# Audio tower on eight cores: values products by two chunks of keys, maxima masked in place, seven probability tiles

## The chip, the cores and the metric

The kernel runs on one Trainium2 chip, on 8 cores at once, one launch. Each core computes one of eight samples by itself; nothing is exchanged between cores. The time is device microseconds of the slowest core. Before the change it is 314.34 us, the median of 3 runs (313.51 to 321.17).

The engines of a core: PE is TensorE (matrix products, with PEld for its weight loads), DVE is VectorE, ACT is ScalarE, POOL is GpSimd, and SP is SyncE, which here only issues DMAs. Matrix products write to PSUM, of which the kernel uses eight banks.

## What is computed

Each sample `x` is 128 channels by 750 tokens. The width is 256, with 16 heads of 16. Cut to what matters:

```python
h = ewma_both_ways(x).T @ W.T + b                       # token step, 750 x 256
h = h + attn0(norm(h))      # causal, scores / sqrt(256), softmax, values, @ Wo
h = h + experts(norm(h))    # top-1 of 8: xhat = norm, gelu((xhat*s+b) @ w1 + b1) @ w2 + b2
h = h + attn1(norm(h))      # rotary positions, causal, scores / sqrt(16), softmax, @ Wo.T
h = h + int8_product(norm(h), rhs)   # rows of lhs and columns of rhs rounded to 8 bits
```

with `norm` the mean and variance of a row (eps 1e-5) and the scores of each attention masked above the diagonal.

## The kernel before

The 750 tokens are 6 blocks of 125 (`TB`), or 3 parts of 250 (`TP`, `NP = 3`, two blocks each). Heads go in 4 groups of 4 (`GH`). Queries and keys are split in three 16-bit pieces and lie spread over 96 partitions (`qp`, `kp`), so that one product of 16-bit numbers gives a score of full width; three more rows of `qp` carry minus the row's maximum, so that the exponential needs no further operation.

The whole kernel is a list of named steps with dependencies (`all_steps`), and a planner (`program`) that places them. It knows for each step how long it takes on each engine (`WORK`), how long a transfer takes (`MOVE`), a priority (`FIRST`) and an earliest time (`FROM`), and it makes one list of steps per engine (`ORDER`). On the chip each engine walks its list in order (`walk`); semaphores say when a step's inputs are there. So the numbers in those tables decide the order of the instructions and nothing else.

The steps the change touches:

- `max` (L834 on TensorE, L1394 and L1397 on VectorE): the scores once for their row maxima. Blocks at the diagonal are masked by one VectorE pass that adds `causal` to the bank, keeps the maximum, and writes the masked scores, which nobody reads, to the tile `aside` in 16 bits. 128 passes in all; a small instruction reads each one's accumulated maximum. A round of maxima is split in three pieces (L1415 to L1422).
- `shift` (L847 on TensorE, a copy to `mt` on ScalarE, and a DMA L1125 from `mt` into the rows of `qp`, on ScalarE's queue): puts the maxima into the query rows.
- `scores` (L865 on TensorE, two banks `st`) and their exponential (L1134 on ScalarE) into one of the `RING = 5` tiles `probs`; blocks at the diagonal are masked on GpSimd (L1271). A chunk is a block of keys for one part of queries and one group of heads.
- `values` (L883): the product of one chunk's `probs` with the values `va`, added up in the bank `acc`; a step for each chunk, 96 steps of four products, each shown as two records. It waits for the exponential or the mask of its chunk.
- `sums` (L1079, `os<-acc`), `turn` (L894), `ao` (L754), `wo` (L762): the division, transposition and output product of the attention.
- `stats` on VectorE, `root` on GpSimd (L1257 to L1262, which makes `rstd` and `offset` = minus mean times `rstd`), and `apply` on ScalarE (L1086, two blocks a part).
- `w1` (L933, L934) with its gelu (L1157), and `w2` (L944): the experts. ScalarE holds one set of functions at a time; a change between gelu and exp shows as an `ACT_TABLE_LOAD`.
- `qk0` (L1035), `copies`, `mid0`, `low0`, `pack` (L1050): the first part's queries and keys, split on chip, the others by `qk`, `mid`, `low` and a way through DRAM (`out` L717 and `strips` L728 on SP). `loads` (L708 on SP) are seven loads of weights for the later layers, issued behind the last of layer 0's strips.
- The last two blocks' own steps (L993 to L1027), with `ffn` (L1523 on VectorE) of the part before among them.

## Time and profile before

| | |
|---|---|
| median of 3 runs | 314.34 us (313.51 to 321.17) |
| profiled execution | 314.82 us, span 313.1 us of its slowest core, core 7 |
| spans of the 8 cores | 305.4 us (core 6) to 313.1 us (core 7) |
| mean granted TensorE clock | 0.955 (core 6) to 0.922 (core 7) of full speed |
| idle time of TensorE on core 7 | 313.1 - 269.4 = 43.7 us |

The page of the profile is of core 7. A row of a timeline gives the start, the length, the engine, the line, the operation with output and inputs, how many instructions it joins, and in brackets how long the engine was idle ahead of it and what released it. Rows joined under one count overlap a little with their neighbours, as products are pipelined. The DMA queue of an engine is shown as SPq or ACTq, with the time that its instruction took to issue; the landing is seen at whoever waits for it.

### The profile page before, as it was taken

How to read it: one execution, taken by the hardware profiler on the slowest of the kernel's cores; microseconds unless marked ns; L12 is line 12 of the kernel's file. 1: busy time of each engine (PE TensorE's matmuls, PEld its weight loads, DVE VectorE, ACT ScalarE, POOL GpSimd, SP SyncE). 2: the span in 40 equal slices, each digit the busy share in tenths (PEclk: the TensorE clock that was granted, in tenths of full speed). 3: DMA queues.
4: the chain of work that ended last, by engine and by line, in shares of the span. 5: the costliest groups of instructions: out<-in, count | busy, mean ns of one | idle time of the engine just before them, and what ended most of it. 6: DMA issues, size and time to landing. Idle time of an engine off the chain costs nothing. (4 is left out here: it accounts for less than half of the span.)

```text
span 313.1 us, 6206 instructions; the slowest of 8 cores (305.4 to 313.1 us)
## 1 busy us (share of the span) xinstructions
PE 269.4 (86%) x2246; PEld 183.8 (59%) x2246; DVE 211.9 (68%) x661; ACT 184.7 (59%) x331; POOL 65.1 (21%) x137
## 2 busy tenths in 40 slices
PE   2959999939999999989789879869998999999842
PEld 1728987527566748666555467755674755665321
DVE  5526677955457999764118669266994989995575
ACT  8786758404446657693874254355566477666710
POOL 9450003301112316200301021024111131100320
PEclk9996999955579999999999979998999999999995
DMA  6000495890000000000000676100037000010011
GB/s 166 34 0 0 136 241 113 209 303 2 1 2 3 2 1 3 3 1 3 0 0 16 164 215 166 35 2 2 0 121 183 0 3 1 3 36 2 2 33 33
DMA packets 13740, 17.51 MB, mean 56 GB/s; under 512 B 2080, under 2 KB 11534, under 8 KB 13710
## 3 DMA queue, kind: packets, MB, share of 16 engines
q1 hardware_dynamic: 13188, 16.99, 19.8%
q8 instruction: 18, 0.29, 0.4%
q10 hardware_dynamic: 522, 0.12, 0.2%
q14 instruction: 12, 0.10, 0.1%
HBM read 12.38 MB, written 4.61 MB: 54 GB/s over the span
## 5 line engine op out<-in xcount | busy, mean ns | idle before, releaser
L1134 ACT ACTIVATE probs<-st 125x500 f32<-125x500 f32 x168 | 91.9, 585 | 56.1 <-PE st L865 55.0
L1394 DVE CUSTOM_DVE_ANT_0 aside<-bank,causal 125x500 bf16<-125x500 f32 (+1 forms) x128 | 74.6, 608 | 14.5 <-PE bank L834 13.5
L865 PE MATMUL st<-qp,kp 99*125 99x250 bf16 (+1 forms) x384 | 63.8, 277 | 9.2 <-ACT probs L1134 5.3
L834 PE MATMUL bank<-kp,qp 96*125 96x250 bf16 (+1 forms) x384 | 70.7, 281 | 0.5 <-DVE mx L1394 0.2
L1271 POOL TENSOR_SCALAR_AFFINE_SELECT probs<-probs 125x500 f32<-125x500 f32 x48 | 30.4, 637 | 174.2 <-ACT probs L1134 174.1
L834 PEld LDWEIGHTS bank<-kp,qp 96*125 96x125 bf16 x384 | 46.4, 146 | 21.1 <-issue 12.0
L883 PE MATMUL acc<-probs,va 125*17 125x250 f32 (+1 forms) x768 | 55.2, 369 | 0.8 <-POOL probs L1271 0.3
L865 PEld LDWEIGHTS st<-qp,kp 99*125 99x125 bf16 x384 | 41.6, 145 | 24.1 <-ACT probs L1134 17.0
L1397 DVE TENSOR_REDUCE mx<-bank 125x1 f32<-125x250 f32 (+2 forms) x88 | 41.4, 482 | 13.6 <-PE bank L838 8.7
L1356 DVE TENSOR_TENSOR res<-bank,res 125x256 f32<-125x256 f32 x20 | 8.5, 423 | 36.8 <-PE bank L945 21.5
L1079 ACT ACTIVATE xt<-bank 128x500 f32<-128x500 f32 (+4 forms) x24 | 12.9, 537 | 17.8 <-PE bank L1020 8.0
L883 PEld LDWEIGHTS acc<-probs,va 125*17 125x17 f32 x768 | 13.8, 96 | 15.9 <-issue 10.2
L774 PE MATMUL bank<-w_first,hidden 128*125 128x256 f32 x24 | 8.2, 523 | 6.2 <-DVE hidden L1305 6.2
L944 PE MATMUL bank<-w,hidden 128*125 128x256 f32 x48 | 11.7, 387 | 2.1 <-ACT hidden L1157 2.1
L1086 ACT ACTIVATE xn<-res,offset,rstd 125x256 f32<-125x256 f32 x22 | 11.9, 591 | 2.2 <-POOL offset L1262 2.2
L1079 ACT ACTIVATE os<-acc 128x250 f32<-128x250 f32 x24 | 9.1, 381 | 6.8 <-PE acc L883 5.0
L1257 POOL TENSOR_SCALAR veps<-mv 125x2 f32<-125x2 f32 x14 | 3.1, 224 | 47.2 <-DVE mv L1351 46.7
L1079 ACT ACTIVATE parts<-bank 128x500 bf16<-128x500 f32 x10 | 5.7, 586 | 11.4 <-PE bank L799 9.1
L933 PE MATMUL bank<-xt,w 128*128 128x250 f32 x48 | 12.0, 380 | 0.0
L762 PE MATMUL bank<-w_o,xt 128*125 128x256 f32 x40 | 11.7, 418 | 0.1
L944 PEld LDWEIGHTS bank<-w,hidden 128*125 128x125 f32 x48 | 8.5, 187 | 4.5 <-issue 3.3
L952 PE MATMUL bank<-w_qkv,xt 128*125 128x512 f32 x24 | 10.9, 598 | 0.0
(170 smaller groups left out, 381.8 us busy)
## 6 DMA issues: line engine op xcount, KB each, us to landing
qp<-spread SPq DMA_DIRECT2D x30, 125.0 KB, 3.1
kp<-spread SPq DMA_DIRECT2D x30, 125.0 KB, 3.4
spread<-parts SPq DMA_DIRECT2D x8, 375.0 KB, 4.0
w<-in_w SPq DMA_DIRECT2D x2, 512.0 KB, 8.8
w_qvk<-in_wqvk SPq DMA_DIRECT2D x1, 768.0 KB, 8.2
w_qkv<-in_wqkv SPq DMA_DIRECT2D x1, 768.0 KB, 9.8
spread<-parts SPq DMA_DIRECT2D x6, 125.0 KB, 2.4
w_o<-in_wo SPq DMA_DIRECT2D x2, 256.0 KB, 8.3
```

Source lines behind the costliest of these rows:

```text
L762: last = mm(o[0:TB, 0:D], xt[:, c, t * TB:(t + 1) * TB], weights[:, c], start=(c == 0), stop=(c == KC - 1))
L834: last = mm(o[0:TB, j * n + k:j * n + k + w], qp[0:KROWS, p, h0 + j, i % BP * TB:(i % BP + 1) * TB], kp[layer][0:KROWS, (k0 + k) // TP, h0 ...
L865: last = mm(st[n % SBANKS][0:TB, j * nq:(j + 1) * nq], kp[layer][:, kb // BP, h, kb % BP * TB:(kb % BP + 1) * TB], qp[:, p, h, TP - nq:TP] ...
L883: last = mm(acc[32 * j:32 * j + DH + 1, a % ABANKS, TP - nq:TP], va[layer][:, kb, g * GH + j, :], probs[:, n % RING, j * nq:(j + 1) * nq], ...
L933: mm(to, w_1[:, k, m * 128:(m + 1) * 128], xt[:, k, tokens(p)], start=(k == 0), stop=False)
L944: mm(o[0:TB, 0:D], ghid[p % 2][:, m, j * TB:(j + 1) * TB], w_2[:, m, :], start=(m == 0), stop=False)
L1079: return nc.scalar.activation(o, i, ACT.Copy)
L1086: last = nc.scalar.activation(dst[:, t, :], src[:, t, :], ACT.Identity, bias=offset[:, t:t + 1], scale=rstd[:, t:t + 1])
L1134: nc.scalar.activation(probs[:, chunk % RING, half * 500:(half + 1) * 500], st[n % SBANKS][0:TB, 0:500], ACT.Exp, scale=scale).then_inc(s_ ...
L1271: g.affine_select(out=o, in_=o, compare_op=ALU.is_ge, fill=0.0, base=0, pattern=[[0, GH], [1, TB]], channel_multiplier=-1).then_inc(s_mask ...
L1394: ins = v.tensor_tensor_reduce(masked[:, (layer * NUNITS + FIRST_UNIT[r] + u) % ASIDE, 0:n], o[0:TB, 0:n], causal[:, T - n:T], 1.0, NEG, A ...
L1397: ins = v.tensor_reduce(to, o[0:TB, 0:nh * n].rearrange("p (h t) -> p h t", h=nh), AX.X, ALU.max)
```

## The change

- `RING` goes from 5 to 7 tiles of probabilities. The tiles have 128 partitions now, and the token weights and the token bias lie in tile 6 at first, which the first exponentials don't use.
- A `values` step takes two chunks: it waits for both, then multiplies both. 96 steps become 48, of the same products.
- The masked maximum writes its 32-bit result into the bank it reads; `aside` goes, and `causal` is cut to 500 columns.
- Six of the 14 normalisations (`BY_VECTOR`) are applied on VectorE with mean and `rstd`, and `root` leaves out its two `offset` operations there. `ones` is set by VectorE in `rhs`. The semaphores of norms are one per part.
- `qk0`: two copies on ScalarE that write two places each, smaller copies on GpSimd, two subtractions on VectorE.
- `loads` is two steps, which SP walks one behind the other.
- `WORK`, `MOVE`, `LINE`, `FIRST`, `FROM` and a few dependencies of the planner have other numbers, so the order is another one.

```diff
-RING = 5
+RING = 7
-ASIDE = MBANKS + 1
+BY_VECTOR = {(0, 0), (0, 1), (0, 2), (1, 0), (2, 0), (3, 0)}
...
-FIRST = {("ao", 0): 17, ("ao", 1): -101, ("apply", 0): 14, ("max", 0): 2, ("max", 1): -13, ("out", 0): 17,
+FIRST = {("ao", 0): 203, ("ao", 1): 32, ("apply", 0): 91, ("copies", 0): -303, ("max", 0): 136, ("max", 1): -30,
...
-            def values(s, layer, p, g, k):
+            def values(s, layer, p, g, pair):
+
+                for k in (2 * pair, 2 * pair + 1):
+                    await_probs(layer, p, g, k)
+                for k in (2 * pair, 2 * pair + 1):
+                    sum_values(layer, p, g, k)
...
+            def apply(s, n, p):
+
+                src, dst = (xn, xh) if n == 2 else (res, xn)
+                dve.wait_ge(s_rstd[n][p], 1)
+                for t in blocks_of(p):
+                    last = v.tensor_scalar(dst[:, t, :], src[:, t, :], mv[:, t, 0:1], rstd[:, t:t + 1], ALU.subtract, ALU.mult)
+                last.then_inc(s_norm[n][p], 1)
...
-                    ins = v.tensor_tensor_reduce(masked[:, (layer * NUNITS + FIRST_UNIT[r] + u) % ASIDE, 0:n], o[0:TB, 0:n], causal[:, T - n:T], 1.0,
+                    ins = v.tensor_tensor_reduce(o[0:TB, 0:n], o[0:TB, 0:n], causal[:, SPLIT * TB - n:SPLIT * TB], 1.0,
                                                  NEG, ALU.add, ALU.max, to)
...
-                copy(grown[:, :, t, :, :, 2], o[0:TB, :].rearrange("p (w h d) -> p w h d", w=2, h=H)).then_inc(s_high0, 1)
+                exact = o[0:TB, :].rearrange("p (w h d) -> p w h d", w=2, h=H).unsqueeze(4)
+                copy(grown[:, 0, t, :, :, 0:2], exact[:, 0].broadcast_to([TB, H, DH, 2]))
+                copy(grown[:, 1, t, :, :, 2:4], exact[:, 1].broadcast_to([TB, H, DH, 2])).then_inc(s_high0, 1)
...
-                                       ("w2", w_2[:].rearrange("p c n -> p (c n)"), w2_in),
-                                       ("rhs", rhs_t[:].rearrange("p c n -> p (c n)"), rhs_in),
+                                       ("w2", w_2[:].rearrange("p c n -> p (c n)"), w2_in)):
+                    sp.dma_start(dst, src).then_inc(s_load[name], 16)
+
+            def loads2(s):
+                for name, dst, src in (("rhs", rhs_t[:].rearrange("p c n -> p (c n)"), rhs_in),
```

What the new order does is seen at three places. The first is TensorE behind the `shift` of round 2, the last round of maxima ahead of part 1 of layer 0's attention: its rows go to `qp` by DMA, and the first product that reads them is the `scores` step `st<-qp,kp 125x250 x4` in both pieces. Before (L834 is `max`, L754 is `ao`):

```order
L834 MATMUL bank<-kp,qp 125x250
L834 MATMUL bank<-kp,qp 125x125
L754 MATMUL bank<-w_first,xh 128x125 x4
L834 MATMUL bank<-kp,qp 125x250
L834 MATMUL bank<-kp,qp 125x125
L834 MATMUL bank<-kp,qp 125x250
L834 MATMUL bank<-kp,qp 125x125
L834 MATMUL bank<-kp,qp 125x250
L834 MATMUL bank<-kp,qp 125x125
L865 MATMUL st<-qp,kp 125x250 x4
```

After (L921 is `turn`, L850 is `max`, L881 is `scores`, L768 is `ao`):

```order
L921 MATMUL bank<-ident,os 125x128 x4
L850 MATMUL bank<-kp,qp 125x250
L850 MATMUL bank<-kp,qp 125x125
L850 MATMUL bank<-kp,qp 125x250
L850 MATMUL bank<-kp,qp 125x125
L850 MATMUL bank<-kp,qp 125x250
L850 MATMUL bank<-kp,qp 125x125
L881 MATMUL st<-qp,kp 125x250 x4
L768 MATMUL bank<-ident,xh 128x125 x4
```

The `ao` stood ahead of the scores that read the new rows, with three maxima behind it; now it stands behind them.

The second is ScalarE in the experts of part 1 of layer 0 (L1157 is the gelu of `w1`, L1134 the exponential, L1086 an apply). Before:

```order
L1157 ACT_TABLE_LOAD
L1157 ACTIVATE hidden<-bank,bias 128x250 x2
L1134 ACT_TABLE_LOAD
L1134 ACTIVATE probs<-st 125x500
L1086 ACTIVATE xn<-res,offset,rstd 125x256 x2
L1134 ACTIVATE probs<-st 125x500 x2
L1157 ACT_TABLE_LOAD
L1157 ACTIVATE hidden<-bank,bias 128x250 x2
L1079 ACTIVATE xt<-bank 128x2x250
L1134 ACT_TABLE_LOAD
```

After (L1184, L1161; the same place):

```order
L1161 ACTIVATE probs<-st 125x500 x4
L1184 ACT_TABLE_LOAD
L1184 ACTIVATE hidden<-bank,bias 128x250 x4
L1161 ACT_TABLE_LOAD
L1161 ACTIVATE probs<-st 125x500 x2
L1106 ACTIVATE xt<-bank 128x2x250
L1161 ACTIVATE probs<-st 125x500 x5
```

The gelu of both halves stands together, one pair of table loads is left there of two, and the apply has gone.

The third is TensorE at the end of the last group of heads (L978, L986 belong to `qt` and `ffn`, L1005 is the last turn). Before:

```order
L865 MATMUL st<-qp,kp 125x250 x2
L883 MATMUL acc<-probs,va 17x250 x4
L865 MATMUL st<-qp,kp 125x250 x6
L883 MATMUL acc<-probs,va 17x125 x4
L883 MATMUL acc<-probs,va 17x250 x4
L865 MATMUL st<-qp,kp 125x250 x4
L883 MATMUL acc<-probs,va 17x250 x8
L978 MATMUL bank<-identb,xn 128x125 x4
L1005 MATMUL bank<-w_first,os 125x128 x4
L986 MATMUL bank<-w_qvk,xt 125x256 x4
```

After (L910 is `values`, L1005 and L1013 are `qt` and `ffn`, L1032 is the last turn):

```order
L1013 MATMUL bank<-w_qvk,xt 125x256 x4
L881 MATMUL st<-qp,kp 125x250 x4
L881 MATMUL st<-qp,kp 125x125 x4
L881 MATMUL st<-qp,kp 125x250 x2
L910 MATMUL acc<-probs,va 17x250 x8
L881 MATMUL st<-qp,kp 125x250 x6
L910 MATMUL acc<-probs,va 17x125 x4
L910 MATMUL acc<-probs,va 17x250 x4
L881 MATMUL st<-qp,kp 125x250 x4
L910 MATMUL acc<-probs,va 17x250 x8
L1032 MATMUL bank<-ident,os 125x128 x4
```

The products of `ffn` stand ahead of the last scores now, and the values products come as pairs.

## Rows read from the trace of the kernel before

**Rows 1.** Page, head line and part 1: busy time, share of span, instructions.

```profile
span 313.1 us, 6206 instructions; the slowest of 8 cores (305.4 to 313.1 us)
PE 269.4 (86%) x2246; PEld 183.8 (59%) x2246; DVE 211.9 (68%) x661; ACT 184.7 (59%) x331; POOL 65.1 (21%) x137
```

**Rows 2.** Windows, core 7: stretch, length, engines' busy (x), PEclk, DMA share, GB/s.

```profile
61.00:71.00 10.00, 4.23 (x23) 3.17 (x22) 5.44 (x24) 1.06 (x3) 0.00 (x0) 0.61 0.88 280
71.00:90.00 19.00, 19.00 (x110) 12.00 (x109) 8.31 (x28) 8.62 (x16) 3.10 (x5) 0.50 0.01 2
151.00:163.00 12.00, 9.01 (x70) 5.71 (x63) 0.42 (x1) 11.65 (x18) 1.38 (x3) 1.00 0.00 0
248.00:283.00 35.00, 33.89 (x354) 22.07 (x354) 32.73 (x115) 23.78 (x48) 7.05 (x13) 1.00 0.03 9
```

**Rows 3.** Windows of core 6, the same columns.

```profile
71.00:90.00 19.00, 18.52 (x183) 12.39 (x181) 15.69 (x53) 12.56 (x26) 4.75 (x8) 0.95 0.01 3
```

**Rows 4.** Timeline of TensorE: start, length, line, xcount, [idle before].

```profile
265.40 0.38 PE L865 MATMUL st<-qp,kp 99*125 99x250 bf16 x2
265.72 0.62 PE L883 MATMUL acc<-probs,va 125*17 125x250 f32 x8
266.26 0.32 PE L834 MATMUL bank<-kp,qp 96*125 96x250 bf16 x1
```

**Rows 5.** Timeline of TensorE, two values steps together.

```profile
275.08 0.38 PE L865 MATMUL st<-qp,kp 99*125 99x250 bf16 x2
275.30 0.33 PE L834 MATMUL bank<-kp,qp 96*125 96x250 bf16 x2
275.55 1.04 PE L883 MATMUL acc<-probs,va 125*17 125x250 f32 x16
276.52 1.13 PE L762 MATMUL bank<-w_o,xt 128*125 128x256 f32 x4
```

**Rows 6.** Page, part 5: costliest groups, busy us and mean ns, idle before.

```profile
L1134 ACT ACTIVATE probs<-st 125x500 f32<-125x500 f32 x168 | 91.9, 585 | 56.1 <-PE st L865 55.0
L1394 DVE CUSTOM_DVE_ANT_0 aside<-bank,causal 125x500 bf16<-125x500 f32 (+1 forms) x128 | 74.6, 608 | 14.5 <-PE bank L834 13.5
```

**Rows 7.** Timeline of ScalarE, 151 to 163 us.

```profile
153.96 1.28 ACT L1134 ACT_TABLE_LOAD   x1
155.25 0.59 ACT L1134 ACTIVATE probs<-st 125x500 f32<-125x500 f32 x1
155.74 1.08 ACT L1086 ACTIVATE xn<-res,offset,rstd 125x256 f32<-125x256 f32 x2
157.79 1.28 ACT L1157 ACT_TABLE_LOAD   x1
```

**Rows 8.** Timeline of TensorE in the same stretch.

```profile
155.89 0.43 PE L865 MATMUL st<-qp,kp 99*125 99x250 bf16 x2 [1.90 <-ACT probs L1134]
```

**Rows 9.** Timeline, SP's and ScalarE's queues and TensorE, 61 to 71 us.

```profile
61.28 0.67 SPq L708 DMA_DIRECT2D w_o<-in_wo  x1
62.81 1.21 ACTq L1125 DMA_DIRECT2D qp<-mt  x1
65.45 0.86 PE L754 MATMUL bank<-w_first,xh 125*128 125x125 f32 x3 [1.71 <-DVE xh L1434]
70.68 1.09 PE L865 MATMUL st<-qp,kp 99*125 99x250 bf16 x4 [3.22 <-DMA qp<-mt]
```

**Rows 10.** Groups by line and shape, VectorE.

```profile
L1584 DVE TENSOR_TENSOR xh<-bank,probs 125x512 f32<-125x512 f32 x2 | 1.7, 852 | 5.5 <-ACT probs L1079 5.5
L1295 DVE MEMSET acc<- 128x512 f32 x1 | 0.5, 485 | 1.0 <-POOL neghalf L1221 1.0
```

**Rows 11.** Chain of waits, its last 20 us: start, length, engine, tile.

```profile
293.53 1.07 ACT xn L1086 x2
299.44 0.79 DVE xh L1523 x2
301.07 0.42 DVE res L1356
```

More of the change, by code:

```diff
@@ L167 @@
 }
-LINE = 1.7
+LINE = 1.2
 HOP = 0.15
@@ L194, in shift_of, with was_shifted @@
+FROM = {"scan": 4.7, "prepare": 10.0, "picks": 40.0, "b2": 100.0, "bias1": 45.0, "rhs": 110.0, "w2": 30.0}
 def shift_of(layer, p, g):
     return ("shiftpe", ROUND_OF[p, g], g % 2) if (layer, p) == (0, 0) else ("shift", layer, ROUND_OF[p, g])
+def was_shifted(layer, r):
+    return [("shiftpe", r, half) for half in range(2)] if layer == 0 and ROUNDS[r][0] == 0 else [("shift", layer, r)]
 def turned_round(layer, r):
@@ L420, in held @@
             n = chunk_of[s[1:5]] - RING
-            return n >= 0 and ("values",) + chunk_list[n] not in ended
+            return n >= 0 and ("values", *chunk_list[n][:3], chunk_list[n][3] // 2) not in ended
         return False
```

161 lines of the change are left out of this document (89 added, 72 removed).

## The prediction

> **What bounds the kernel now.** I read the page first. It is the slowest of eight cores, and TensorE is busy 269.4 us of a span of 313.1, against 211.9, 184.7 and 65.1 for VectorE, ScalarE and GpSimd [rows 1]. So TensorE idles 43.7 us in all, and the time is the sum of what TensorE has to do and of the places where it must wait. A change can shorten it in three ways: less TensorE time where TensorE is full, a shorter wait where it is not, or a shorter chain at the end, where little runs side by side.
>
> Then I cut the span into stretches, since the mean over it hides these places [rows 2]. In 248 to 283 TensorE has 33.89 of 35 us, but VectorE stands close behind it with 32.73: what TensorE saves there it can cash in only in part. In 151 to 163 TensorE has 9.01 of 12 us while ScalarE is full (11.65): there ScalarE is the bound. In 61 to 71 TensorE has 4.23 of 10 us, an idle time of 5.8 us, and the DMA engines are 0.88 busy. In 71 to 90 it is busy all through, but at a granted clock of 0.50, which is 1.2 of 2.4 GHz. Core 6 ran the same stretch at 0.95 and put 183 matmul records into it where core 7 put 110 [rows 2, 3]. 73 matmuls at core 6's 19/183 = 0.10 us are 7.6 us, and that is all the distance between the fastest core (305.4) and the slowest (313.1) [rows 1]. The clock fell on core 7 behind the idle place at 61 to 71, so that place costs twice.
>
> **The values products by twos.** 96 steps of one chunk become 48 of two. The products, their sizes and their number stay; only what stands between two chunks goes. A step alone starts at 265.72, and the next operation at 266.26: 0.54 us [rows 4]. Two steps that happen to stand together start at 275.55, the next operation at 276.52: 0.97 us for both [rows 5]. So standing together saves 2 x 0.54 - 0.97 = 0.11 us at the exit. At the entry, the score step ahead of a values step holds TensorE 0.32 us (265.40 to 265.72) where one ahead of another bank product holds it 0.22 (275.08 to 275.30) [rows 4, 5], and a pair enters once instead of twice: 0.10 more. Together 0.2 us for each chunk that comes to stand behind another. In the order before, 11 chunks already do; in the new one 49 do, as every second chunk must and one pair meets the next. Of the 38 new ones 4 lie ahead of the idle place at 61 us, which swallows what comes before it. Of the other 34, 16 are in layer 0, where I count them in full (16 x 0.2 = 3.2 us), and 18 in layer 1, where VectorE is so close behind [rows 2] that I count half (1.8 us). **-5.0.**
>
> **What a pair waits for.** A pair needs the exponentials of both chunks before its first product. An exponential takes 0.585 us [rows 6], and in the new order TensorE has less other work between the last score step of a pair and the pair (by the orders, a median of 1.4 us against 2.5, and none at all in three of 48). With nothing between, TensorE waits for one or two exponentials, 0.6 to 1.1 us; five such places at 0.3 us beyond what was waited for there before give **+1.5**. Seven tiles of probabilities instead of five are what lets the scores run ahead; bounds: 0 if ScalarE is ahead everywhere, 5 if half of the 48 pairs wait 0.2 us.
>
> **ScalarE's full stretch.** The first-expert steps of two halves stood apart, with exponentials between: table loads at 153.96 and 157.79, each 1.28 us and each of its own group, and between them an apply of two activations, 1.08 us [rows 7]. In the new order both halves stand together, so two table loads go (2.57 us), and this apply goes to VectorE, which works 0.42 of the 12 us here [rows 2]. That is 3.6 us less for ScalarE, more than TensorE's idle time of 12 - 9.01 = 3.0. One wait of 1.90 is released by an exponential [rows 8]. Of the 3.0 I count 2.5, since first score and last gelu still have to follow each other: **-2.5**. The activation behind the load at 153.96 starts at 155.25, 1.29 later, so a load costs its own 1.28 and nothing behind it [rows 7]. The Trainium skill ("ScalarE: Activation LUTs", What ACT_TABLE_LOAD costs) gives about 1.28 us for the load and about 1.38 us of drain on top, 2.66 for every switch. By that, two loads fewer would free 5.3 us of ScalarE; the trace shows the load's time and not the drain's, and TensorE's idle time would cap either at 3.0.
>
> **The idle place at 61 us.** The maxima of round 2 are written into the query rows by a DMA issued on ScalarE's queue at 62.81; the first product that needs it starts at 70.68, after 3.22 us of waiting that follow 1.71 of another wait [rows 9]. SP issued the last of seven weight loads at 61.28, so the small DMA shares the engines with 3 MB of weights. The diff splits the loads in two steps, but both stand one behind the other on SP with no wait between, so the transfers come as before. By the orders, TensorE now has less other work among the 16 maxima ahead of this DMA, so it is issued earlier, I estimate by two steps of a search, some 1.2 us (two passes of 608 ns [rows 6]); but SP's chain to the weight loads starts later by about as much, because a piece of the keys now comes behind other packs and products. So the DMA is issued earlier and lands when the traffic ends, about where it did. What differs is the work done ahead of it: before, TensorE had also turned one part's attention output and searched one maximum more by 70.68, 0.86 us and some 0.2 us, which is now still to do. **+1.0**, between -4 (the DMA lands with its own issue) and +3 (the traffic ends 1.2 later and the low clock lasts longer).
>
> **The masked maximum in place.** 128 passes of 608 ns on average now write 32-bit values into their own PSUM bank instead of 16-bit ones aside in SBUF [rows 6]. No row shows such a write with a matrix input. VectorE's only write to PSUM is a memset of 512 columns in 0.49 us, less than a masked pass, so the write does not look like a brake; from above, a pass of 512 columns with a bank and an SBUF tile as inputs and 32-bit output takes 852 ns [rows 10], which scaled to the mean width of 437 columns is 0.73, 0.12 us over the 0.608, or 15 us over 128 passes. I take 0, as the width of the output is not what sets any pass I can compare. The tile aside falls away too, but the bank came free when the pass ended, and still does.
>
> **Applies on VectorE.** Six of the fourteen normalisations go from ScalarE (two at 1.08 the pair [rows 7]) to VectorE, and GpSimd loses two short operations ahead of each. In the first layer's opening this takes one engine's work to another that waits as long; it and the wider copies for the first keys I take as 0, cover being the loads and scans that the opening waits for. Price if the cover is gone: one apply, 1.1 us.
>
> **The tail.** The chain of waits ends through an apply on ScalarE at 293.53 (1.07 us) between exponentials that the last products need, and through two scalings on VectorE at 299.44 (0.79) ahead of the two additions of 0.42 at 301.07 [rows 11]. The new order puts the apply before the last groups and the scalings before the last turn, and the statistics of the first block before the addition of the second (-0.4). Against it the last pair waits for both chunks: 0.97 - 0.54 = +0.43. I count the apply in full, the scalings in full: -1.07 - 0.8 - 0.4 + 0.43 = **-1.8.**
>
> **The sum**: -5.0 + 1.5 - 2.5 + 1.0 + 0 - 1.8 = -6.8. The profiled execution took 314.82, 313.1 of it span; the median of the runs is 314.34, 0.5 less. 314.34 - 6.8 = **307.5 us**.
>
> **Rivals.** *A, the row DMA lands earlier.* No step of the program orders it behind the weights. If its few packets are served between those of the weights, it lands with its own issue, 1.2 us or more earlier, and with less traffic in flight at that time maybe 3; TensorE's idle time of 5.8 shrinks by that, and a shorter idle time can leave the slowest core less of its 7.6 us at the low clock. 3 of the one and 2 of the other make 302.5, so 300 to 304. Against it: issued at 62.81, it took until the traffic was nearly over. The Trainium skill ("DMA: Bandwidth & Descriptors", Queues, rings and completion order) says that each DMA engine goes round its queues packet by packet; by that the transfer should hang on its own issue more than on the queue of weights, and it is the rule of this case. The trace so far speaks for the traffic more than for the rule. Chance 0.20.
>
> *B, the pairs wait for what they save.* In layer 1 the pair follows its scores so closely that ScalarE's exponentials set the pace; the 5.0 is eaten, by 24 pairs at 0.2 us, while the 2.5 and 1.8 come in part. 314.34 - 2.5 + 1.0 = 312.8, so 311 to 315. For it: where TensorE waits on exponentials, it does so at score steps and for 1.90 at a time [rows 8]. Against: ScalarE works 59 per cent of the span [rows 1]. Chance 0.17.
>
> *C, the in-place write is dear.* VectorE is the second bound, 32.73 of 35 us, and other full stretches look alike [rows 2]. From 0.06 us a pass on (7.7 us in 128) it uses up the gain of 6.8; at the upper bound of 0.12 it costs 15 us of VectorE, of which some two thirds lie on the path where both engines are full: 307.5 + 10 = 317.5, so 314 to 325. Chance 0.12, of which 0.10 over 2 per cent slower.
>
> **Chances and range.** Forecast case 304 to 311, chance 0.51; A 0.20, B 0.17, C 0.12. A measurement tells about 2 per cent from no change, so faster means under 308.05. The forecast case lies about half under it (0.27), A in full (0.20): faster 0.47; slower is C's 0.10; the rest, 0.43, is within 2 per cent. The range reaches from 300.5 (A but for its edge) to 314.5 (B in full, the start of C), which leaves some 0.06 below and 0.13 above.
>
> **What would show it.** Right: values products in twos with some 0.2 us less TensorE time a pair, and TensorE's busy time 4 to 7 us lower; six table loads for gelu and exp instead of eight, and TensorE's idle time in that stretch under 1 us; the masked pass still at 608 ns; the first product after the row DMA starting at 68 to 72 us with a wait of 4 us or more ahead of it on that engine; the last addition-to-store chain without apply or scaling in it. Wrong: a masked pass over 0.66 us (C); many waits of values products on exponentials (B); the row DMA landing well before the weight traffic ends (A); a slowest core whose low clock lasts for another time than 27 us, which moves the total by up to 7.6 us without any of my steps.

## The result: 0.9 per cent slower, and the profile after

The changed kernel takes 319.96 us (median of 20 runs, 314.59 to 340.72), the one before 316.41 (20 runs, 312.98 to 334.83). The ratio is **1.0086, with a 95 per cent interval of 1.0052 to 1.0119**: slower by 2.7 us, where 6.8 us faster was forecast. The medians of all runs lie further apart than the ratio since in some runs a whole die is held at a lower clock, and the ratios in this text leave those runs out.

The page of the changed kernel (core 2; `L1435` is the masked maximum and the read of it, with busy us, mean ns and idle time before):

```profile
span 313.7 us, 6219 instructions; the slowest of 8 cores (306.3 to 313.7 us)
PE 265.4 (85%) x2246; PEld 187.6 (60%) x2246; DVE 221.1 (70%) x676; ACT 175.0 (56%) x319; POOL 63.3 (20%) x124
...
L1435 DVE CUSTOM_DVE_ANT_0 bank<-bank,causal 125x500 f32<-125x500 f32 (+1 forms) x128 | 76.7, 628 | 6.3 <-PE bank L850 6.2
...
L1435 DVE DVE_READ_ACCUMULATOR2_ANT mx<- 125x1 f32 x128 | 18.2, 142 | 0.0
```

Against [rows 1] TensorE has 4 us less to do, ScalarE 9.7 less, and VectorE 9.2 more. Against [rows 6] the masked pass is 20 ns longer, and the small instruction that reads its maximum, 10.5 us in 128 before, is now 18.2.

Windows of the same core (length, busy of PE, PEld, DVE, ACT, POOL with counts, PEclk, DMA share, GB/s), beside [rows 2]:

```profile
49.00:61.00 12.00, 10.30 (x89) 6.21 (x89) 11.16 (x40) 3.48 (x7) 1.70 (x3) 0.86 0.75 170
61.00:71.00 10.00, 7.34 (x56) 4.30 (x55) 2.52 (x10) 4.91 (x10) 3.06 (x5) 0.50 0.75 267
71.00:90.00 19.00, 18.06 (x167) 14.16 (x167) 14.10 (x49) 8.27 (x17) 5.33 (x7) 0.77 0.01 2
151.00:163.00 12.00, 10.86 (x73) 6.88 (x74) 4.39 (x7) 6.21 (x12) 0.64 (x1) 1.00 0.00 0
248.00:283.00 35.00, 32.59 (x343) 22.01 (x339) 29.34 (x101) 22.98 (x46) 6.01 (x12) 1.00 0.03 9
```

TensorE's idle place at 61 to 71 is half as large (7.34 of 10 us busy), but the clock is at 0.50 in it and has been falling since 49 to 61. In 151 to 163 TensorE idles 1.1 us in place of 3.0, but the experts come 3 us sooner in the changed kernel, so this window cuts off their first wait. Followed by its steps, the stretch has these two waits, 1.8 us in all:

```profile
151.20 0.62 PE L768 MATMUL bank<-ident,xn 125*128 125x125 f32 x4 [0.87 <-ACT hidden L1184]
153.72 0.43 PE L881 MATMUL st<-qp,kp 99*125 99x250 bf16 x2 [0.94 <-ACT probs L1161]
```

In 248 to 283 TensorE has 32.59 of 35 us where it had 33.89.

The granted clock differs from core to core, so I compare two cores that had nearly the same: core 6 of before (0.955, span 305.4) and core 3 of after (0.957, 306.3). Before:

```profile
0.00:213.00 213.00, 181.51 (x1482) 129.52 (x1483) 140.04 (x422) 130.76 (x220) 49.38 (x107) 0.96 0.25 67
213.00:231.00 18.00, 16.64 (x172) 11.34 (x170) 17.39 (x56) 11.40 (x25) 3.19 (x5) 1.00 0.32 90
231.00:283.00 52.00, 50.36 (x504) 31.73 (x504) 41.21 (x142) 34.14 (x70) 8.74 (x16) 1.00 0.08 21
283.00:305.40 22.40, 11.14 (x91) 5.20 (x90) 13.54 (x42) 7.75 (x17) 3.76 (x10) 0.76 0.08 24
```

After:

```profile
0.00:213.00 213.00, 184.77 (x1524) 135.86 (x1524) 151.48 (x450) 125.03 (x218) 48.29 (x96) 0.96 0.24 67
213.00:231.00 18.00, 14.30 (x144) 9.74 (x143) 14.64 (x51) 9.11 (x20) 3.25 (x7) 1.00 0.49 131
231.00:283.00 52.00, 46.93 (x494) 30.99 (x493) 43.88 (x146) 33.29 (x68) 8.49 (x15) 1.00 0.03 7
283.00:306.30 23.30, 11.05 (x90) 5.65 (x90) 10.25 (x31) 7.44 (x16) 3.03 (x6) 0.80 0.08 23
```

Added up over the four windows, TensorE is busy 259.7 us before and 257.1 after, 2.6 us less, and its idle time rises from 45.7 to 49.2 us, 3.5 more.

Next, the times at which each reaches the same steps. The best marks are the `shift`s, one behind each round of maxima. At the first two of layer 1 the changed kernel is 4.5 us ahead (L847 before, L863 after):

```profile
197.75 0.24 PE L847 MATMUL bank<-identb,ms 125*48 125x125 bf16 x1
193.21 0.24 PE L863 MATMUL bank<-identb,ms 125*48 125x125 bf16 x1
```

(It reaches the last query and key product of layer 1 6.8 us sooner, at 202.45 for 209.28, but that product also has another place in the new order.) TensorE's timeline around the next search, after (L863 is the `shift`, L768 `ao`, L776 the two `wo`, L850 a maximum):

```profile
213.93 0.24 PE L863 MATMUL bank<-identb,ms 125*48 125x125 bf16 x1
...
217.62 0.62 PE L768 MATMUL bank<-ident,xh 125*128 125x125 f32 x4 [0.94 <-DVE xh L1475]
218.96 1.96 PE L776 MATMUL bank<-w_o,xt 128*125 128x256 f32 x8 [0.72 <-issue]
220.76 0.66 PE L850 MATMUL bank<-kp,qp 96*125 96x250 bf16 x6
...
230.44 0.21 PE L863 MATMUL bank<-identb,ms 125*48 125x125 bf16 x1 [0.79 <-DVE ms L1463]
```

and VectorE in it:

```profile
220.10 0.42 DVE L1397 TENSOR_TENSOR res<-bank,res 125x256 f32<-125x256 f32 x1 [2.62 <-PE bank L776]
220.96 0.42 DVE L1397 TENSOR_TENSOR res<-bank,res 125x256 f32<-125x256 f32 x1 [0.44 <-PE bank L776]
```

Before (L847 is the `shift`):

```profile
217.47 0.21 PE L847 MATMUL bank<-identb,ms 125*48 125x125 bf16 x1
...
229.69 0.21 PE L847 MATMUL bank<-identb,ms 125*48 125x125 bf16 x1 [0.35 <-DVE ms L1422]
```

At the shift of round 2 the changed kernel is 3.5 us ahead, at that of round 3 it is 0.75 behind. Part of this difference of 4.3 us is work and no loss: by the shift of round 3 the changed kernel has done `ao` and both `wo` of part 0 (0.62 and 1.96 us), which the kernel before does at 231 to 237. At the shift of round 4 it is 0.6 ahead again (244.49 for 245.12), so 2.9 us of the lead are lost between rounds 2 and 4. In the new order the last turn, `ao` and both `wo` of part 0 stand in one piece between the fourth and the fifth maximum; they wait for each other through ScalarE and VectorE, TensorE idles 0.94 and 0.72 us, and VectorE, which has twelve maxima of that round still to do, idles 2.62 and 0.44 us. From there on the two run level: TensorE has 3.4 us less to do in 231 to 283 (46.93 against 50.36, since output and `ffn` steps came sooner) and is 0.9 us behind at the last shift (278.16 for 277.28).

The third reading is what TensorE waits for (us in total, times, longest), before and after on these two cores:

```profile
PE st L865 <- ACT probs L1134: 5.3, 7, 2.2
PE st L865 <- DMA qp<-mt: 3.7, 1, 3.7
...
PE acc L883 <- ACT probs L1134: 0.2, 1, 0.2
```

```profile
PE st L881 <- ACT probs L1161: 7.8, 11, 2.2
...
PE acc L910 <- ACT probs L1161: 2.9, 3, 1.1
```

The wait for the row DMA, 3.7 us, is gone. The waits for exponentials have gone from 5.5 us to 10.7, of which 2.9 stand at three pairs.

### The profile page after: what moved, and what is told of

It is laid out like the page before. It is cut to its first block and busy times, and to the rows that moved or that the text cites. A ratio compares the mean times of both kernels' runs of the same rounds, so it can differ in the third digit from the quotient of the medians.

```text
span 313.7 us, 6219 instructions; the slowest of 8 cores (306.3 to 313.7 us)
## 1 busy us (share of the span) xinstructions
PE 265.4 (85%) x2246; PEld 187.6 (60%) x2246; DVE 221.1 (70%) x676; ACT 175.0 (56%) x319; POOL 63.3 (20%) x124
## 5 line engine op out<-in xcount | busy, mean ns | idle before, releaser
L1161 ACT ACTIVATE probs<-st 125x500 f32<-125x500 f32 x168 | 91.6, 586 | 55.8 <-PE st L881 52.7
L1435 DVE CUSTOM_DVE_ANT_0 bank<-bank,causal 125x500 f32<-125x500 f32 (+1 forms) x128 | 76.7, 628 | 6.3 <-PE bank L850 6.2
L850 PE MATMUL bank<-kp,qp 96*125 96x250 bf16 (+1 forms) x384 | 68.8, 280 | 2.6 <-DVE mx L1435 1.7
L881 PE MATMUL st<-qp,kp 99*125 99x250 bf16 (+1 forms) x384 | 62.4, 277 | 8.0 <-ACT probs L1161 7.3
L850 PEld LDWEIGHTS bank<-kp,qp 96*125 96x125 bf16 x384 | 45.8, 145 | 21.5 <-issue 10.7
L881 PEld LDWEIGHTS st<-qp,kp 99*125 99x125 bf16 x384 | 41.0, 144 | 20.9 <-ACT probs L1161 15.5
L910 PE MATMUL acc<-probs,va 125*17 125x250 f32 (+1 forms) x768 | 47.5, 368 | 4.0 <-ACT probs L1161 2.9
L910 PEld LDWEIGHTS acc<-probs,va 125*17 125x17 f32 x768 | 18.2, 99 | 19.0 <-issue 7.2
L1106 ACT ACTIVATE xt<-bank 128x500 f32<-128x500 f32 (+4 forms) x24 | 12.9, 539 | 17.8 <-PE bank L768 8.3
L1435 DVE DVE_READ_ACCUMULATOR2_ANT mx<- 125x1 f32 x128 | 18.2, 142 | 0.0
L1106 ACT ACTIVATE os<-acc 128x250 f32<-128x250 f32 x24 | 9.1, 380 | 14.8 <-PE acc L910 14.6
L776 PE MATMUL bank<-w_o,xt 128*125 128x256 f32 x40 | 12.1, 436 | 0.7 <-issue 0.7
L788 PE MATMUL bank<-probs,hidden 128*125 128x256 f32 x24 | 7.2, 468 | 6.3 <-DVE hidden L1338 6.3
L1106 ACT ACTIVATE parts<-bank 128x500 bf16<-128x500 f32 x10 | 5.6, 585 | 12.3 <-PE bank L815 9.5
L1106 ACT ACTIVATE qp<-bank 96x1000 bf16<-96x1000 bf16 (+1 forms) x8 | 8.0, 996 | 6.7 <-PE bank L1086 6.3
```

The costliest lines, as they stand in the source:

```text
L776: last = mm(o[0:TB, 0:D], xt[:, c, t * TB:(t + 1) * TB], weights[:, c], start=(c == 0), stop=(c == KC - 1))
L850: last = mm(o[0:TB, j * n + k:j * n + k + w], qp[0:KROWS, p, h0 + j, i % BP * TB:(i % BP + 1) * TB], kp[layer][0:KROWS, (k0 + k) // TP, h0 ...
L881: last = mm(st[n % SBANKS][0:TB, j * nq:(j + 1) * nq], kp[layer][:, kb // BP, h, kb % BP * TB:(kb % BP + 1) * TB], qp[:, p, h, TP - nq:TP] ...
L910: last = mm(acc[32 * j:32 * j + DH + 1, a % ABANKS, TP - nq:TP], va[layer][:, kb, g * GH + j, :], probs[:, n % RING, j * nq:(j + 1) * nq], ...
L1106: return nc.scalar.activation(o, i, ACT.Copy)
L1161: nc.scalar.activation(probs[:, chunk % RING, half * 500:(half + 1) * 500], st[n % SBANKS][0:TB, 0:500], ACT.Exp, scale=scale).then_inc(s_ ...
```

## The experiments

| kernel | ratio to before | interval |
|---|---|---|
| the change | 1.0086 | 1.0052 to 1.0119 |
| before, masked in place | 1.0061 | 1.003 to 1.0092 |
| change, masked aside | 1.0005 | 0.9967 to 1.0043 |
| change, waits apart | 1.004 | 0.9998 to 1.0082 |
| change, maxima among the output steps | 1.0038 | 0.9984 to 1.0092 |
| change, output steps far behind | 1.0419 | 1.0363 to 1.0474 |
| change, order at 49 to 61 us as before | 1.0065 | 1.0033 to 1.0097 |
| before, products by twos | 1.0113 | 1.0058 to 1.0167 |
| before, gelus together | 1.0029 | 0.9976 to 1.0082 |
| before, loads held (two runs of it) | 0.9821, 0.9824 | 0.9707 to 0.9935, 0.9757 to 0.9892 |
| change, loads held | 1.0079 | 1.0031 to 1.0127 |
| change, order at 49 to 61 and loads held | 0.9989 | 0.9943 to 1.0035 |
| mended: these, aside, waits apart, maxima among output | 0.9865 | 0.9772 to 0.9959 |
| mended, output weights first | **0.9742** | 0.9683 to 0.9801 |
| the same, loads not held | 0.986 | 0.9791 to 0.9929 |
| the same, 29 of 48 pairs apart | 1.0028 | 0.9977 to 1.0079 |

### The masked maximum, in place and aside

```diff
# the kernel before, in place
-    ins = v.tensor_tensor_reduce(masked[:, (layer * NUNITS + FIRST_UNIT[r] + u) % ASIDE, 0:n], o[0:TB, 0:n], ...
+    ins = v.tensor_tensor_reduce(o[0:TB, 0:n], o[0:TB, 0:n], ...
# the changed kernel: the reverse, with two tiles of its own and two behind the dead weights of w_qvk
```

> The kernel before with one edit: the masked maximum writes its 32-bit result into the bank that it reads; order, tiles and everything else stay. In the changed kernel's trace a masked pass takes 628 ns instead of 608 and the read of its maximum 142 instead of 82, and passes of 500 columns follow each other at 0.636 us instead of 0.60, so 0.037 us in 128 passes is 4.7 us of VectorE. Theory A (the in-place write is what ate a good part of the gain): 317 to 319 us, 0.8 to 1.5 per cent over the kernel before, with the same 628 and 142 ns. Rival B (VectorE has room, it was the new order): within 0.3 per cent of the kernel before although the passes are as long.

> The changed kernel, its order kept, but the masked maximum writes 16-bit values to four tiles in SBUF again instead of its own bank. In the kernel before the in-place write alone cost 0.61 per cent (1.9 us), with a masked pass of 628 ns. Theory A (that cost adds to the rest of the change as it stands): passes of 608 ns and reads of 82 ns again, and 1.5 to 3 us faster than the changed kernel, ratio to the kernel before 1.000 to 1.004. Rival B (the changed order has VectorE waiting anyway, for instance 3.1 us at 217 to 221 us): less than 0.7 us.

Measured: 1.0061 and 1.0005. Groups by line and shape, the kernel before with only the write in place:

```profile
L1394 DVE CUSTOM_DVE_ANT_0 bank<-bank,causal 125x500 f32<-125x500 f32 x64 | 42.6, 697 | 2.8 <-PE bank L834 2.5
L1394 DVE CUSTOM_DVE_ANT_0 bank<-bank,causal 125x375 f32<-125x375 f32 x64 | 34.5, 560 | 11.3 <-PE bank L834 11.0
L1394 DVE DVE_READ_ACCUMULATOR2_ANT mx<- 125x1 f32 x128 | 18.2, 142 | 0.0
```

In the changed kernel the same three numbers are 696, 560 and 142 ns; with the tiles aside they are 671, 543 and 82. One after another, passes of 500 columns start every 0.636 us in place and every 0.60 aside. So the in-place write costs about 0.037 us each, 4.7 us of VectorE over 128, and 0.6 per cent of the kernel alone, less than the 0.8 to 1.5 expected, and 0.8 when it is taken out of the change. The interval without it lies wholly under the changed kernel's. This is the largest single loss that the runs show, and it was measured from both ends. The edit changes two things at once, the place (PSUM for SBUF) and the width (32 bits for 16); which of them costs the time no run separates.

### The waits of a pair

```diff
-                for k in (2 * pair, 2 * pair + 1):
-                    await_probs(layer, p, g, k)
                 for k in (2 * pair, 2 * pair + 1):
+                    await_probs(layer, p, g, k)
                     sum_values(layer, p, g, k)
```

> The changed kernel, its order kept, but a values step waits for the first chunk, multiplies it, and then waits for the second. Theory A (the waits for both chunks cost what the prediction put at 1.5 us; the trace shows 2.9 us of waits of values products on exponentials in three places): 1 to 2 us faster than the changed kernel, with those waits down to under 1.5 us. Rival B (the wait only changes its place, since the next step in line waits for the same exponentials): within 0.3 us.

Measured 1.004. The waits of values products on exponentials fall from 2.9 us in three places to 0.9 in two. The interval overlaps that of the change, so the gain of 0.5 per cent (1.4 us) is likely and not shown.

### The products by twos

```diff
+for s in STEPS:                        # the kernel before
+    if s[0] == "values" and s[4] % 2 == 0:
+        line = [x for x in ORDER["PE"] if x != s]
+        at = line.index((*s[:4], s[4] + 1))
+        ORDER["PE"] = line[:at] + [s] + line[at:]
```

> The kernel before with one edit: on TensorE the first values step of each two is put directly ahead of the second, each with its own wait; five tiles, all else as before. Theory A (each chunk that comes to stand behind another saves 0.2 us of TensorE, 37 more do so): TensorE's busy time 7 us lower and the kernel 3 to 5 us faster. Rival B (products of values that come later hold the tiles and the sums back, and what TensorE saves is waited for again): within 1 us, TensorE's busy time down, its idle time up by as much.

Measured 1.0113, slower. Groups of the values products, before (core 6, clock 0.955) and with twos (core 0, clock 0.956):

```profile
L883 PE MATMUL acc<-probs,va 125*17 125x250 f32 (+1 forms) x768 | 52.9, 356 | 0.8 <-POOL probs L1271 0.3 <-ACT os L1079 0.3 <-ACT probs L1134 0.2
```

```profile
L898 PE MATMUL acc<-probs,va 125*17 125x250 f32 (+1 forms) x768 | 45.1, 351 | 0.2 <-ACT probs L1149 0.2
```

7.8 us less for 37 more chunks behind another: 0.21 us each in this group's own time, the price forecast. TensorE as a whole has less of it: on these two cores its busy time fell by 1.5 us (259.7 to 258.2) where 7 were expected, and its idle time rose by 3.3. The waits for exponentials went from 5.3 us in 7 places to this:

```profile
PE st L880 <- ACT probs L1149: 9.3, 14, 2.2
```

The likely reason is that with five tiles a product that comes later gives its tile back later, the exponential waits for the tile, and the score step for its bank. This is argued and not shown: the waits of exponentials on values products only went from 0.9 to 1.7 us. Then the pairs of the changed order were taken apart, with the first product five steps behind its scores:

> The changed kernel with the pairs taken apart on TensorE: the product of the first chunk of each two stands five steps behind its scores, that of the second where the pair stood, each with its own wait. Theory A (a pair saves 0.2 us of TensorE, so undoing it costs where TensorE is the bound): slower than the changed kernel with separate waits in the pair (ratio to before 1.004) by 1 to 3 us, ratio 1.007 to 1.013. Rival B (pairs gain nothing, since TensorE waits for exponentials and for VectorE at other places, and put the products late): 1.000 to 1.006.

It took 339 us in its fastest run: on core 3 TensorE waited 6.1 us for GpSimd's masks and 5.8 for copies of the sums. That is the placing and no test of the pairs. The second attempt used nine steps, in the mended kernel:

> The mended kernel with the output weights first (ratio 0.9742, interval 0.968 to 0.980), with the pairs taken apart: the first product of a pair stands nine steps behind its scores (five were too few: 6.1 us of waits on GpSimd's masks and 5.8 on the copies of the sums), unless the pair comes sooner, so 29 of the 48 pairs are apart. Theory A (a pair saves 0.2 us of TensorE time, here where little else holds it): 29 x 0.2 = 5.8 us at most, 2 to 5 us slower, ratio 0.981 to 0.990. Rival B (TensorE's time in the pairs is not what bounds): 0.971 to 0.978, with new waits on masks or copies under 2 us.

Measured 1.0028 against 0.9742 with all pairs together. The products' group, together (core 3, clock 0.970):

```profile
L935 PE MATMUL acc<-probs,va 125*17 125x250 f32 (+1 forms) x768 | 45.6, 353 | 2.5 <-POOL probs L1329 1.1 <-ACT probs L1186 0.9 <-ACT os L1131 0.4
```

and apart (core 3, clock 0.966):

```profile
L944 PE MATMUL acc<-probs,va 125*17 125x250 f32 (+1 forms) x768 | 51.5, 358 | 4.9 <-POOL probs L1338 3.1 <-ACT probs L1195 0.9 <-ACT os L1140 0.8
```

5.9 us over 29 pairs taken apart is again 0.20 each. On these two cores the span grew by 9.6 us (299.3 to 308.9), of which TensorE's busy time is 7.1 (254.7 to 261.8) and its idle time 2.5; waits on masks alone grew by 2.0, which is the placing. So here pairs do gain time, some 6 to 7 us, more than expected. Why the whole busy time follows the group in these two kernels and did not in the kernel before stays open.

### The output steps of layer 1 amid the search

```diff
+put("PE", [("turn", 1, 0, 1)], ("max", 1, 3, 9))          # far behind
+put("PE", [("ao", 1, 0)], ("values", 1, 1, 0, 1))
+put("PE", [("wo", 1, 0), ("wo", 1, 1)], ("max", 1, 4, 1))
...
+put("PE", [("max", 1, 3, 4), ("max", 1, 3, 5)], ("turn", 1, 0, 1))   # interleaved
+put("PE", [("max", 1, 3, 6), ("max", 1, 3, 7)], ("ao", 1, 0))
+put("DVE", [("max", 1, 3, 4), ("max", 1, 3, 5), ("max", 1, 3, 6)], ("turn", 1, 0, 1))
```

(`put` takes steps out of an engine's list and sets them behind another.)

> The changed kernel with the last turn, the attention output and the output products of part 0 of layer 1, and what follows on them (statistics, apply, quant), put behind the maxima of the third round, as in the kernel before. On cores with equal clock the changed kernel is 6.6 us ahead of the kernel before at 212 us, and 0.7 us behind it at the shift of that round (230.4 against 229.7), and VectorE idles 3.1 us in between. Theory A (these steps in the midst of the search are where the gain went): the shift of round 3 comes at 226 to 227, and the kernel is 2.5 to 4 us faster than the changed one. Rival B (later stretches are bound by something else, and the output work has to be done anyway, later): the shift is early, but the end moves by less than 1 us.

Measured 1.0419: I had moved the apply and the quant along, and on core 6 TensorE waited 2.64 us for an exponential at 242 us and 3.12 us for VectorE's `xn`, the quant, at 247. This says nothing on the theory. The smaller edit does:

> The changed kernel with four maxima of round 3 of layer 1 put between the last turn, the attention output and the output products of part 0, which stand in one piece there and leave VectorE 3.1 us idle; nothing else is moved (the run with all these steps moved far behind had its own new waits of 2.7 and 3.1 us at the apply and quant that I had moved along). Theory A (this idle time of VectorE is where part of the gain was lost): the shift of round 3 comes 1.5 to 2.5 us earlier and the kernel is 1 to 2.5 us faster than the changed one. Rival B (what follows is held by something else): the shift is early, the end moves by less than 0.5 us.

Measured 1.0038. On the same core 3 of both, 0.55 us ahead from the start, the shift of round 3 comes 1.8 us earlier (228.61 for 230.44), 1.3 of it from the edit; by round 5 that lead is back at 0.4. So the place costs 1.3 us, a little less than the 1.5 to 2.5 expected, and the stretch behind it gives most of it back; the ratio's gain of 0.5 per cent has an interval that overlaps, so it is likely and not shown.

### The idle place at 61 us

In the changed order the shift of round 1 stands behind the maxima of round 2, and half of part 0's attention behind that. TensorE, core 3, in that search:

```profile
54.21 0.43 PE L850 MATMUL bank<-kp,qp 96*125 96x250 bf16 x2 [0.21 <-DVE mx L1435]
```

and ScalarE (L1106 the copy of the shift, ACTq the row DMA):

```profile
56.76 1.00 ACT L1106 ACTIVATE qp<-bank 3x1000 bf16<-3x1000 bf16 x1 [5.40 <-PE bank L1086]
...
59.82 1.19 ACTq L1152 DMA_DIRECT2D qp<-mt  x1
```

TensorE waits 0.21 us for VectorE at six steps one behind another, ScalarE idles 5.4 us, and the granted clock falls between 55 and 61.5 us on the eight cores, where it fell between 62 and 66 before. The order of before, put back here:

> The changed kernel with one edit of its order in layer 0: the shift of round 1 goes back ahead of the maxima of round 2, and the scores and values of part 0 stand between these maxima, as in the kernel before. In the changed kernel TensorE waits 0.21 us at each of the maxima at 52 to 58 us, the granted clock falls at 54 to 57 us (before: 60 to 64), and ScalarE idles 5.4 us up to 56.8. Theory A (this order costs both time and clock): the scores of part 1 start 2 to 4 us earlier unless the DMA of the maxima holds them, the clock falls at 60 us or later, and the kernel is 2 to 4 us faster. Rival B (the first product that reads the maxima then waits for its DMA, as in the kernel before, and the time at 70 us is the same): within 1 us, with a wait of 2 us or more on the DMA.

Measured 1.0065. The granted clock now falls between 62 and 67 us on seven of the eight cores (at 52.6 on the eighth), and its mean rises from 0.930 to 0.942, so it is this order that brings the clock down early. But the wait for the row DMA is there again, larger:

```profile
71.07 1.09 PE L899 MATMUL st<-qp,kp 99*125 99x250 bf16 x4 [5.63 <-DMA qp<-mt]
```

Then the loads themselves, in both kernels:

```diff
             def loads(s):
+                sp.wait_ge(s_mrow[0], 16)
```

> The kernel before with one edit: SP issues the seven weight loads only when the DMA of round 2's maxima has landed. Theory A (the traffic of the loads holds that DMA, issued at 62.8 and landed at 70.7): it lands 2 to 2.5 us after its issue, the wait of 3.2 us at 70.7 goes, the low clock that follows is shorter, and the kernel is 3 to 6 us faster, unless the weights come late. Rival B (the DMA goes between the packets of the loads by itself and lands late for another reason): same wait, same time. Where the weights come late, a wait of the first output product or of the b2 and bias steps on DMAs shows it.

> The kernel before with the weight loads held, once more, since its interval (0.971 to 0.994) is wide. Theory A: 0.978 to 0.986, TensorE's wait for the row DMA gone on every core. Rival B: nearer to 1 than 0.99.

Measured 0.9821 and 0.9824. Timeline of the second (ACTq the row DMA, SPq the first load, then the first product that reads the rows):

```profile
62.63 1.21 ACTq L1126 DMA_DIRECT2D qp<-mt  x1
...
65.33 0.34 SPq L709 DMA_DIRECT2D misc<-in_misc  x1
...
67.06 1.04 PE L866 MATMUL st<-qp,kp 99*125 99x250 bf16 x4
```

The row DMA, issued at 62.63, has landed by 65.33, when SP goes on: 2.7 us. In the kernel before it was issued at 62.81 and held TensorE until 70.68 [rows 9]. The traffic of the loads costs it 5 us and the kernel 1.8 per cent. Part of this is the clock, whose mean rises from 0.940 to 0.952.

> The changed kernel with the weight loads held until the DMA of round 2's maxima has landed, nothing else. In the changed kernel TensorE does not wait for that DMA, since half of part 0's attention was left for the time at 59 to 69 us. Theory A (so holding the loads gives nothing here and makes the first output product at 72.5 us wait for its weights, 2.7 us with the other order): ratio 1.006 to 1.018. Rival B (the traffic slows other things too): 0.99 to 1.00.

Measured 1.0079, against 1.0086. With the order of the change the same wait gives nothing, since TensorE has other work there and does not wait for that DMA.

> The changed kernel with the search of round 2 interleaved with the scores and values of part 0 as before (alone: ratio 1.0065 against 1.0086, with a new wait of 5.6 us on the row DMA), and with the weight loads held until that DMA has landed. Theory A (the DMA waits for the weights' traffic): the wait of 5.6 us goes, and the kernel is 4 to 6 us faster than with the order alone, ratio 0.985 to 0.994. Rival B (the weights come late for the first output product at 72 us and the bias step at 81 us, which the changed order has earlier): waits of 2 us or more on these loads, ratio 0.995 or more.

Measured 0.9989: 0.8 per cent better than with the order alone and not the 4 to 6 us expected, since the wait for the row DMA is gone (0.6 us are left), but the first output product, which the change put at 72 us, now waits 2.68 us for its weights.

### ScalarE's full stretch

```diff
+put("ACT", [("w1", 1, 1)], ("w1", 1, 0))      # the kernel before
```

> The kernel before with one edit on ScalarE's list: the gelu of the second half of part 1's experts stands right behind that of the first, so two table loads (2.57 us) go; the apply stays on ScalarE. Theory A (the prediction's step of 2.5 us, of which 1.08 was the apply): TensorE's idle time of 3.0 us in 151 to 163 falls to about 1.5, and the kernel is 1 to 1.5 us faster, which the interval may just show. Rival B (the exponentials that now stand behind both gelus hold TensorE instead): within 0.5 us with a wait of 2 us or more of a score step.

Measured 1.0029 (0.9976 to 1.0082), no gain, as the rival had it. Two table loads are gone, and the score step behind them waits longer, 2.62 us for 1.90 [rows 8]:

```profile
156.49 0.43 PE L876 MATMUL st<-qp,kp 99*125 99x250 bf16 x2 [2.62 <-ACT probs L1145]
```

> The kernel before with two edits: the weight loads held until the DMA of round 2's maxima has landed (alone: ratio 0.982, interval 0.971 to 0.994) and the gelu of part 1's two halves together. Theory A: the gains add, 0.978 to 0.986, that is 307 to 309.5 us. Rival B (the held loads' gain was of its two undisturbed runs alone): 0.99 to 1.00.

Measured 308.44 us, from one run, which is no more than holding the loads gives.

### All that helped, together

> The changed kernel with all that helped: maxima masked aside (-0.8 per cent alone), each chunk's wait just ahead of its product (-0.5), maxima between the output steps of layer 1 (-0.5), the order at 49 to 61 us (-0.2), the loads held. Theory A (the costs are separate places and add up): ratio 0.970 to 0.982 to the kernel before, 305 to 309 us. Rival B (they fill the same idle time): 0.985 to 0.995.

> The mended changed kernel (ratio 0.9865, interval 0.977 to 0.996) with the output weights loaded ahead of the small constants, since its first output product waits 2.8 us for them. Theory A: the wait goes and the kernel is 2 to 3 us faster, ratio 0.976 to 0.982. Rival B (the stretch is held elsewhere, or the low clock comes anyway): 0.984 to 0.99.

Measured 0.9865, so the single gains did not add up to the 0.970 to 0.982 expected, and then, with the output weights loaded first, **0.9742**, the fastest kernel of the study, 304.65 to 307.68 us. The page of this last one, and its row DMA and output product (L907, L802):

```profile
span 303.8 us, 6195 instructions; the slowest of 8 cores (298.7 to 303.8 us)
PE 257.3 (85%) x2246; PEld 183.3 (60%) x2246; DVE 217.4 (72%) x676; ACT 174.5 (57%) x319; POOL 63.2 (21%) x124
```

```profile
64.98 0.65 PE L907 MATMUL st<-qp,kp 99*125 99x250 bf16 x4 [0.96 <-DMA qp<-mt]
...
69.08 1.13 PE L802 MATMUL bank<-w_o,xt 128*125 128x256 f32 x4 [1.80 <-DMA w_o<-in_wo]
```

> The same mended kernel (pairs together) with the weight loads issued at once, as in the kernel before and in the changed one. Theory A (the traffic of the loads holds the row DMA and is worth as much here as in the kernel before, 1.8 per cent): TensorE waits 4 to 6 us for the row DMA, ratio 0.990 to 0.998. Rival B (the other mends do it): ratio under 0.982.

Measured 0.986, with the wait back:

```profile
69.09 1.09 PE L906 MATMUL st<-qp,kp 99*125 99x250 bf16 x4 [6.00 <-DMA qp<-mt]
```

So of the 2.6 per cent that the mended kernel gains on before, 1.2 are the held loads, and 1.4 come from the change with its order, tiles and waits mended. A good part of both is the clock: with the loads held it stays full on all eight cores up to 70 us in the profiled execution, and its mean is 0.964, against 0.952 without and 0.940 before. And the one line that holds the loads takes the kernel before to 0.9824 by itself; what the mended change adds to that is 0.8 per cent, with intervals that overlap.

## Why the prediction was wrong, point by point

Two steps failed. The masked maximum in place was put at 0 and cost 1.9 us alone and 2.5 us in the change. And the waits that the saved work runs into were put at +1.5: on cores of equal clock TensorE was busy only 2.6 us less and idle 3.5 us more. Mended in these points and in its order, and with the loads as they were, the change comes to 0.986, 7.1 us better than as it stands; the forecast was 0.978. The 2.4 us between the two stay open.

**The products by twos (-5.0).** The price of 0.2 us a chunk was right for the group of these products: 0.21 and 0.20 in two pairs of kernels. In the changed kernel the group fell from 52.9 us to 46.1 at nearly equal clock. But TensorE's whole busy time fell by 2.6 us there: of the rest, part is work that the new order does at half clock (7.76 us busy in 61 to 71 us, against 4.31), and the next step failed too.

**What a pair waits for (+1.5).** Mis-sized. TensorE's waits for exponentials rose by 5.2 us (5.5 to 10.7). The three pairs with nothing between waited 0.77, 1.09 and 1.09 us, as the bound said; I missed the score steps, which wait in 11 places instead of 7. That the pairs cause these is not shown: with 29 of them taken apart in the mended kernel the score steps still wait 5.2 us in 9 places, for 6.4 in 11. The new order as a whole may cause them as well.

**ScalarE's full stretch (-2.5).** Mis-sized: TensorE's waits in these steps fell by 1.1 us, from 2.9 (1.90 and 1.04) to 1.8 (0.87 and 0.94). The load's 1.28 us with nothing behind it holds in the changed kernel too:

```profile
148.93 1.28 ACT L1184 ACT_TABLE_LOAD   x1
150.22 1.55 ACT L1184 ACTIVATE hidden<-bank,bias 128x250 f32<-128x250 f32 x4
151.79 1.28 ACT L1161 ACT_TABLE_LOAD   x1
153.08 1.07 ACT L1161 ACTIVATE probs<-st 125x500 f32<-125x500 f32 x2
```

By the 2.66 us of the Trainium skill ("ScalarE: Activation LUTs", What ACT_TABLE_LOAD costs) the activation would start 1.38 us later than it does. But the two loads alone gave nothing (1.0029); what the stretch gained came with the apply and the other moves, which no run took apart.

**The idle place at 61 us (+1.0).** The shift of round 3 of layer 0 comes at 80.60 for 78.83 on equal clocks, but by then the changed kernel has done two output products of 1.03 us that the other has still to do, so by this measure the term is about 0, and that its sign looks right is luck. I had the first product waiting 4 us or more for the row DMA. It doesn't wait: the order put part 0's second half there, at half clock, and took it from the search before, which had hidden it. What rival A expected, a row DMA that lands with its own issue, is wrong: it lands 2.7 us after its issue without the loads and 7.9 with them. The rule of the Trainium skill ("DMA: Bandwidth & Descriptors", Queues, rings and completion order) is that each engine goes round its queues packet by packet; what the prediction drew from it, that the DMA would hang on its own issue, is not so here, since it hung on the traffic. Whether the rule itself holds no run shows, as no trace shows in which order the packets were served.

**The masked maximum in place (0).** This is the term that failed outright. It costs 0.037 us a pass (range given: 0 to 0.12), and the read of the maximum, which the prediction had left out, takes part in it (0.142 us for 0.082). Alone that made the kernel 1.9 us slower. I took 0 because no pass that I could compare showed the output's width. Nor was 0.06 us the point from which it decides: at 0.037 it turned a kernel level with before (1.0005) into one that is slower.

**The tail (-1.8).** On equal clocks the part from the last turn to the end went from 15.0 to 14.3 us, and the last group ahead of it lost as much (0.89 us behind at the last shift, 1.61 at the last turn), two of the three pair waits being in it. Net: nothing.

**The rivals.** B, pairs that wait for what they save, was the mechanism nearest to what happened, at 312.8 us; C, the dear write, was right in kind at a third of its upper price. Each was priced as the only one. Single edits give back 2.5 us (aside), some 1.4 (waits apart) and some 1.5 (maxima among the output steps), the last two within the noise; that is 5.4 of the 9.5 us between -6.8 and +2.7.

**Not in the prediction.** The order of layer 1 between the shifts of rounds 2 and 4 gave back 2.9 us of the lead. I read the orders at three places, and this was none of them. And the clock: over the runs that the ratios count, a core of the changed kernel has a mean granted clock of 0.930 (72 cores), one of before 0.940 (216 cores). Cores with equal clocks differ by about 1 us (at 0.93, 311.7 for 311.0; at 0.94, 311.4 for 309.9); the rest of the distance goes with the clock, which falls earlier at 61 us and again around 85 us on four of the eight cores of the changed kernel.

Of the signs named at the end, the masked pass (608 forecast as unchanged, 628 found) and the waits of values products on exponentials spoke against the forecast; the six table loads, the 0.2 us a pair and TensorE's 4 us less spoke for it. They were right and did not carry the time. Two more signs of being right failed: TensorE's idle time in ScalarE's stretch was to be under 1 us and is 1.8, and the product behind the row DMA was to wait 4 us or more and does not wait.

## What to carry to other kernels

Where two engines are both near full, a saving on one is worth what the other lets through, so read for each place who waits next before a saving is counted. A small transfer on the critical path is worth keeping clear of bulk loads: holding seven loads for one DMA of 11.7 KB gained 1.8 per cent, more than all of the change, and it gained nothing where other work already covered that DMA (1.0079 against 1.0086). And price an edit that repeats 128 times by measuring it alone, since 0.04 us of it is enough to turn the sign.

## What was not expected of the hardware

- An accumulating VectorE pass that writes 32 bits to its own PSUM bank takes 697 ns for 500 columns against 671 with a 16-bit output in SBUF, and the read of its accumulator 142 ns against 82. Whether the place or the width does it is not separated.
- A DMA of 11.7 KB issued from another queue while 3 MB of loads were in flight landed 7.9 us after its issue, and 2.7 us without them.
